# Order of the scores and the first two transposed groups in a cross-attention on TensorE

**Profiler page.** The page is one execution under the profiler, slowest core; times in us unless marked ns, Lnnn a source line. Parts: engine busy times, 40 slices in busy tenths (PEclk is TensorE's granted clock), DMA queues, the critical chain, the costliest instruction groups (busy, mean ns, idle before and its releaser), DMA issues.

```text
span 1683.4 us, 34118 instructions
## 1 busy us (share of the span) xinstructions
PE 1417.1 (84%) x13476; PEld 999.0 (59%) x13476; DVE 900.5 (53%) x1860; ACT 713.3 (42%) x1175; POOL 268.2 (16%) x240
## 2 busy tenths in 40 slices
PE   5597776899689998989898989997766756999998
PEld 3365554465456665656565656665433435888887
DVE  2244776556276665666565666675466564232222
ACT  2131222333266665655555556664322223333432
POOL 0001211000100000000000000000111124544552
PEclk9798888899999999999999999999888757999999
DMA  9990000100000000000000000001333201111110
GB/s 302 280 286 4 0 0 0 40 0 0 1 20 21 21 22 22 21 22 21 21 21 22 21 21 2 22 1 48 56 49 50 43 7 38 58 55 37 37 38 26
DMA packets 127092, 73.98 MB, mean 44 GB/s; under 512 B 75764, under 2 KB 122628, under 8 KB 126724
## 3 DMA queue, kind: packets, MB, share of 16 engines
q1 hardware_dynamic: 126980, 72.26, 15.6%
HBM read 66.48 MB, written 5.77 MB: 43 GB/s over the span
## 4 chain that ended last, share of the span: by engine, by line
PE 56%; issue 34%; DVE 6%; POOL 2%; ACT 1%; POOLq 0%; SPq 0%; DMA 0%; DVEq 0%; ACTq 0%
PE psS L1874 10%; PE psS L1665 7%; PE psA L1678 7%; PE psC L1692 7%; PE psD L1645 5%; PE psD L1653 4%; PE psB L1678 3%; PE psD L1637 2%; PE psB L1886 1%; PE psD L1416 1%; PE psA L1886 1%; PE psD L1886 1%; PE psC L1886 1%; DVE arena L1146 1%; DVE arena L1140 1%
## 5 line engine op out<-in xcount | busy, mean ns | idle before, releaser
L1146 DVE TENSOR_SCALAR_CACHE_REDUCE arena<-psS 128x1604 f32<-128x1604 f32 x128 | 234.1, 1829 | 200.5 <-PE psS L1665 200.4
L781 ACT ACTIVATE arena<-arena,least 128x1604 f32<-128x1604 f32 x128 | 209.0, 1632 | 28.9 <-DVE arena L1146 28.9
L1678 PEld LDWEIGHTS psA<-ident,arena 128*128 128x128 f32 x1024 | 117.7, 143 | 111.3 <-issue 86.3
L1678 PE MATMUL psA<-ident,arena 128*128 128x128 f32 x1024 | 166.7, 287 | 20.2 <-issue 16.6
L788 ACT ACTIVATE arena<-psA 128x512 f32<-128x512 f32 x128 | 76.5, 597 | 148.4 <-PE psA L1678 148.4
L1665 PE MATMUL psS<-relbuf,region 32*128 32x400 f32 (+1 forms) x1024 | 122.1, 546 | 12.5 <-issue 12.5
L1692 PE MATMUL psC<-arena 128*32 128x128 f32 (+1 forms) x3328 | 119.8, 281 | 9.7 <-DVE xnT L1125 4.4
L775 ACT ACTIVATE relbuf<-psD,x_k 128x401 f32<-128x401 f32 x128 | 76.3, 596 | 120.8 <-PE psD L1645 120.8
L552 POOL TENSOR_TENSOR turned<-twin,inv 128x256 f32<-128x256 f32 x32 | 19.7, 614 | 650.6 <-DVE inv L1163 650.6
L1359 DVE TENSOR_TENSOR region<-region,psS 128x512 f32<-128x512 f32 x64 | 44.0, 688 | 146.3 <-POOL hid_low L618 93.4
L1645 PE MATMUL psD<-region,x_wk 128*32 128x401 f32 x1024 | 111.6, 508 | 6.8 <-ACT relbuf L775 5.1
(11 more groups left out here) (291 smaller groups left out, 2682.5 us busy)
## 6 DMA issues: line engine op xcount, KB each, us to landing
arena<-in_ctxT SPq DMA_DIRECT2D x8, 1601.0 KB, 8.0
arena<-in_ctx SPq DMA_DIRECT2D x16, 768.0 KB
region<-in_ctxT SPq DMA_DIRECT2D x16, 600.0 KB, 4.2
region<-in_L_ffn_w12T SPq DMA_DIRECT2D x16, 512.0 KB, 4.3
rel_scratch<-relbuf SPq DMA_DIRECT2D x18, 256.0 KB, 3.5
region<-in_L_ffn_w3T SPq DMA_DIRECT2D x8, 512.0 KB, 5.7
relbuf<-rel_scratch SPq DMA_DIRECT2D x64, 64.0 KB, 2.4
region<-in_ctxT SPq DMA_DIRECT2D x16, 200.5 KB, 2.5
```

What stands on the lines that cost most here:

```text
L781: act.activation(p4[p % 2], p4[p % 2], ACT.Exp, bias=least4[:, p % 2:p % 2 + 1], scale=-1.0, accum_out=total4[:, j, p:p + 1]).then_inc(sem ...
L1146: ts(p4[p % 2].rearrange("p (r k) -> p r k", r=QTR), psS[:, :].rearrange("p (r k) -> p r k", r=QTR)[:, :, 0:WQ], -1.0, None, ALU.mult, ALU ...
L1678: ins = pe.transpose((psA, psB)[g % 2][0:KEYS4[k], i_ * P:(i_ + 1) * P], p4[p % 2][:, k * P:k * P + KEYS4[k]], ident[:])
```

**Old kernel.**

| | before |
|---|---|
| median of 3 runs | 1686.14 us (1685.93 to 1687.38) |
| the profiled execution's own time | 1685.16 us |
| its span in the profile | 1683.4 us |
| PE busy | 1417.1 us (84%) |
| DVE busy | 900.5 us (53%) |
| ACT busy | 713.3 us (42%) |
| mean granted clock of TensorE | 0.925 |
| matmuls of the scores (L1665) | x1024, eight a pair, first at 454.4 us, last at 1156.0 us |

**Task.**

```python
def _L1_xattn_ref(q, k, v, Wq, bq, Wk, bk, Wv, bv, Wo, bo):
    HEADS = 16; D_MODEL = 256; IMG_MODEL = 128; D_K = D_MODEL // HEADS
    B, LQ, _ = q.shape
    LKV = k.shape[1]
    qh = (q @ Wq + bq).reshape(B, LQ, HEADS, D_K).transpose(0, 2, 1, 3)
    kh = (k @ Wk + bk).reshape(B, LKV, HEADS, D_K).transpose(0, 2, 1, 3)
    vh = (v @ Wv + bv).reshape(B, LKV, HEADS, D_K).transpose(0, 2, 1, 3)
    scale = 1.0 / np.sqrt(D_K)
    scores = jnp.einsum('bhqd,bhkd->bhqk', qh, kh) * scale
    attn = jax.nn.softmax(scores, axis=-1)
    out = jnp.einsum('bhqk,bhkd->bhqd', attn, vh)
    concat = out.transpose(0, 2, 1, 3).reshape(B, LQ, D_MODEL)
    return concat @ Wo + bo

x = x + _L1_xattn_ref(_layernorm(x), ctx_512, ctx_512, ...)
```

**Modification.** In each step of the loop on TensorE, the scores of the next pair stand behind this pair's first two transposed groups instead of ahead of them. Nothing else is changed: no instruction is added or removed, and the other engines keep their order.

```diff
             def step(t, j, p, first=False, last=False):
                 ahead = not (last and j == NJ - 1)
+                for g in range(2):
+                    turned(t, j, p, g, first and (j, p) == (0, 0))
                 if not (last and (j, p) == (NJ - 1, PAIRS - 1)):
                     scores(*later4(t, j, p))
-                for g in range(2):
-                    turned(t, j, p, g, first and (j, p) == (0, 0))
                 if p and ahead:
                     values(1 - j, slot4(t, "V", j, p - 1, last), p - 1)
```

**Predicted.** TensorE set the pace at 4.79 us a step; the change closes a loop of 5.6 us. 127 x 0.8 = 102 plus 6, about 108 us, less for a few steps: 105 us, so 1791 us, range 1768 to 1815.

**Outcome.** Run time went up by 7.4%.

The kernel takes 1809.58 us (median of 4 runs, 1808.32 to 1812.21) against 1686.04 us beside it: ratio 1.0736, 95% interval 1.0717 to 1.0755, or 123.5 us more. The mean granted clock of the profiled execution is 0.922, against 0.925.

The account below looks back on a forecast made before the run.

Parts of the forecast that it names:

- The loop, foretold: In a plain step: scores, minimum, exponential, two groups, next scores close a loop of about 5.6 us against 4.79.
- the loss of a plain step: Each plain step takes 0.8 us more, with TensorE idle in front of the first group.
- The handoff from the exponential to the first group: Between the exponential's end and TensorE's first transposed group: an estimated 0.06 us added to the 5.54 us loop.
- The two groups: TensorE's part of the loop: 0.92 us from the start of the first group to the instruction behind the second.
- steps that lose less: A few steps with extra TensorE work lose less, which takes the sum from about 108 to 105 us.
- the lower granted clock: On TensorE, which would now pause in each step: a possible loss above the likeliest case, given no separate size.
- a first group that runs longer after a pause: On TensorE, first groups run longer after a pause: a possible loss above the likeliest case, given no separate size.
- That the other work of a step fits into the loop: On TensorE, values, groups three and four, weighted sums and keys stand behind the scores and take less than the chain.
- Steps with waits on VectorE: Steps waiting for VectorE's copy behind the minimum, like the output projection (1.00 us idle before), lose about 0.92 us.
- The last steps, without keys and values: The last eight steps, which have no keys and values, lose an estimated 0.8 us more each.
- The strongest way to the other side: Transposes started 0.9 us earlier free buffers, hiding the loop behind TensorE's 4.79 us; time stays at 1686 us.

**Why the kernel is slower, and where the prediction was off.**

The main cause: with the first two groups ahead of the scores, TensorE can't begin the next pair's scores before the exponential of this pair is done, and that exponential follows this pair's scores through the minimum. The chain, which ran beside TensorE's work, became a loop. In the trace of the kernel after it reads 4.62 us from the scores to the end of the exponential, 0.13 us to the first group, 1.02 us through two groups to the next scores: 5.77 us a step against the 4.79 us that TensorE needed before. With one group ahead of the scores a step took 5.33 us and the kernel 1757.58 us, between 1686 and 1810.

**What holds a step, one behind the other.** The 0.98 us of a plain step come apart in three. With transposes that read constant data and so wait for no exponential, a step of the new order took 5.35 us: the exponential's wait is the last 0.42. In that run the keys still waited for VectorE's copy of the values, which stands behind the minimum. With the minimum and the exponential cut to half of the columns besides, TensorE waited for nothing in a plain step, and it took 4.98 us: the 0.37 before that belong to this path over the copy. The remaining 0.19 us are TensorE's own. In the old order the constant data left a plain step at 4.79 us, so there the exponential held none. By kernel times, with constant data in both orders, the new order costs 75.3 us in place of 123.5.

**The loop, foretold.** The prediction named the loop and the chain in it, 4.62 us, and the trace after has just that number. Slower by 105 us, at 1791 us, was the forecast; it is 123.5 us, at 1809.58 us, inside the range of 1768 to 1815, near its upper end.

**The mis-sized term.** The loop was put at 5.6 us and took 5.77; the loss of a plain step at 0.8 us and was 0.98. Two pieces were short. The handoff from the exponential to the first group was estimated at 0.06 us without a row for it and took 0.13. The two groups were taken as 0.92 us, the distance from the first group to the values in the old trace; but now the scores stand there, and first group to scores is 1.02 us. A distance between starts belongs to the pair of neighbours it was read from. What the order costs TensorE itself, 0.19 us a step without waits, of which 0.10 lie in those 1.02, goes with the shapes of its matmuls: a plain step of the new order changes between 128*128 (the short last group counted with it), 128*32 and 32*128 four times in place of three. The step with the second half of the queries and no values has five such changes in either order, and takes 5.95 us in both. The Trainium skill, "TensorEngine Tiling (Array Packing)", Key Properties, states that a change of tiling mode drains TensorE. The rows agree as far as they go; no run isolated the drain.

**A total with errors on both sides.** That the total missed by only 18.5 us is in part luck. Within the stage 97 steps lost 0.95 us each on average in place of 0.8, the seven with an output projection 1.6 each, and the last six 2.4 each in place of 1.6. Against that, seven steps with the second half of the queries lost nothing, and ten steps at the turns of the loop over tiles 0.43 each. For steps that lose less the prediction had taken off 3 us; these seventeen lost 9.3 us less than at 0.8 each. Of the two things that it named above the likeliest case, the lower granted clock came in six steps and goes with about 7 us; a first group that runs longer after a pause didn't: at full clock it took 0.65 us behind the wait, and 0.66 in the kernel before.

**That the other work of a step fits into the loop.** It was right by a small margin only, and the reason given, that this work takes less than the chain, left out a wait: the loop through the values' copy and the keys takes 5.35 us, 0.42 less than the one through the exponential, and the keys do wait 0.23 us in the trace after. By the run whose transposes read constant data, a shorter exponential alone would give back no more than those 0.42 us in a plain step.

**Steps with waits on VectorE.** The output projection's step was to lose about 0.92 us: it went from 7.61 to 8.63 us, 1.02 more, and in some tiles to about 10. Steps with the second half of the queries and no values lost nothing (5.95 us in both): TensorE works there without a gap in either order, and this work is longer than the loop of 5.77 us. The last steps, without keys and values, were put at 0.8 us above the others, 1.6 each; six of them lost 14.3 us, 2.4 each, of which about 3 us in all go with the lower granted clock. At full clock a step went from 3.74 to 5.69 us, 1.95 more.

**The strongest way to the other side**, that earlier transposes free buffers and hide the loop, did not come. The first group does start earlier behind its own scores, 4.75 us in place of 5.67, but no wait for a buffer held a plain step before, and after it the first group waits for the exponential itself, in 92 recorded waits.

**What to carry to other kernels.**

When an in-order engine produces work for a chain on other engines and also consumes its result, the production for the next round should stand ahead of the consumption of this one, wherever the chain and the consumption together take longer than the engine's own work of a round. Here the steps whose own work took 5.95 us lost nothing to a loop of 5.77. Before exchanging two pieces of an in-order program, write down the loop that the exchange closes and compare its length with the busy time of one step; then look for the second-longest loop, for it is what remains when the first is cut. A plain step lost 0.98 us here without one instruction more, though the exponential had been ready about 1 us ahead of its use.

**What the runs showed of the hardware.**

The page of the kernel after has 50.1 us more busy time on TensorE (1467.2 against 1417.1 us) for the same 13476 matmuls. So a part of the loss doesn't show as idle time there. In the two traces the scores' busy time rose from 122.1 to 128.0 us (the median matmul from 544 to 598 ns) and that of the values from 109.0 to 118.9; the rest was not broken down. The starts from step to step tell the loss better than the sum of idle time.

Where the output projection waits, the granted clock fell in three tiles and not in the others. Two stretches of the kernel after, each behind an idle time of 1.8 us and the wait of 0.63 us after the projection (window: us, PE busy, PEld, DVE, ACT, POOL, granted clock, DMA share, GB/s):

```profile
812.00:815.00 3.00, 2.66 (x32) 1.36 (x32) 0.29 (x1) 0.00 (x0) 0.00 (x0) 0.50 0.03 5
917.00:921.00 4.00, 3.05 (x40) 1.95 (x41) 1.48 (x4) 0.87 (x3) 0.00 (x0) 1.00 0.00 0
```

At 0.50, the lower of the two levels (1.2 GHz), the keys' matmuls took 1.56 us from first to last in place of 0.86, and such steps were 1.3 to 1.5 us longer. The same happened in three of the last steps (6.93, 7.03 and 6.22 us in place of 5.69), where TensorE had been idle for 2.23, 1.89 and 2.23 us; an idle time of 2.23 us just ahead of these was not followed by the lower clock. These six steps took about 7 us more than steps of their kind at full clock.
